# Attention outputs turned through DRAM instead of on TensorE, and the row maximum turned in the score banks

### Which function is being tuned?

```python
q = split_heads(jnp.einsum('bgc,oc->bgo', x, Wq))
k = split_heads(jnp.einsum('bgc,oc->bgo', x, Wk))
v = split_heads(jnp.einsum('bgc,oc->bgo', x, Wv))
attn = jnp.einsum('bhqd,bhkd->bhqk', q, k) * scale
attn = jax.nn.softmax(attn, axis=-1)
o = jnp.einsum('bhqk,bhkd->bhqd', attn, v)
o = o.transpose(0, 2, 1, 3).reshape(B, G, C)
out = jnp.einsum('bgc,oc->bgo', o, Wp) + bp
```

### Which lines change?

The "out" and "turn" steps go away. A head's raw sums (128 rows of 512) are stored to DRAM; the denominators are read back as 128 x 16, inverted by VectorE at slot 4 of the next head, stored, and read back spread over the head's 16 channel rows, while the sums themselves are read back by channel. GpSimd multiplies the two once every eight heads, in four pieces. The "product" steps take their operand from there, three slots apart, and their statistics follow two slots later, one tile a slot. The "top" transpose moves into the ring of three score banks, and ScalarE instead of VectorE copies it out. The values of a head, which GpSimd copied out of a whole batch's rows, now come by a DMA for each head, 16 float32 of each token. Two more max steps run ahead of the first slot, and the first top transpose comes after all of them.

```diff
-    AHEAD = 12
+    AHEAD = 14
+    PRODUCT_AT, PRODUCT_EVERY = 9, 3
+    STATS_AFTER = 2
...
-        for n in range(HEADS - 1):
-            beside[(n + 1) * TB + 1].append(("out", n, 0))
...
+                at = (b + 1) * H * TB + PRODUCT_AT + PRODUCT_EVERY * j
+                wide[at].append(("product", b, j))
+                for i in range(GT):
+                    stats[at + STATS_AFTER + i].append(b * TB + j * GT + i)
...
+    UNITS = [("turn", 0, 0)] + [("score", 0, q) for q in range(GB)]
+    for g in range(SLOTS):
+        UNITS += [("score", g + 1, q) for q in range(GB) if g + 1 < SLOTS] + [("turn", n, 0) for n in TURNS[g]]
...
-            def load_v(b):
-                sp.dma_start(v_all[:, :, :], v_rows[b].rearrange("(t p) d -> p t d", p=P)).then_inc(v_loaded, 16)
+            def load_v(n):
+                if n >= 2:
+                    pv_summed.ready(sp, (n - 1) * TB - 1)
+                hd = n % H
+                sp.dma_start(vh[:, n % 2, :, 0:HD], v_rows[n // H].rearrange("(t p) d -> p t d", p=P)[:, :, hd * HD:(hd + 1) * HD]
+                             ).then_inc(v_loaded[n % 2], 16)
...
+            def store_out(n):
+                o_copied.ready(sp, n)
+                sp.dma_start(o_rows[n], o_raw[:, n % 2, :]).then_inc(o_stored, 16)
+
+            def load_out(n):
+                rows = o_rows[n].rearrange("(q r) t -> r q t", q=GB)
+                sp.wait_ge(o_stored, (n + 1) * 16)
+                sp.dma_start(den[:, :], rows[HD].rearrange("q (a j) -> q a j", j=TB)).then_inc(den_loaded, 16)
+                den_inverted.ready(sp, n)
+                sp.dma_start(den_rows[n].rearrange("(p j) -> p j", j=TB), rden[:, :]).then_inc(den_stored, 16)
...
+                sp.dma_start(oT[at:at + HD, (n % H) // (H // C), :].rearrange("p (q t) -> p q t", q=GB), rows[0:HD]
+                             ).then_inc(o_loaded, 16)
+                sp.wait_ge(den_stored, (n + 1) * 16)
+                sp.dma_start(over[at:at + HD, :], den_rows[n:n + 1].broadcast_to([HD, N])).then_inc(o_loaded, 16)
...
             for n in range(HEADS):
+                if n >= 1:
+                    store_out(n - 1)
+                    load_out(n - 1)
                 if n + 3 < HEADS:
                     load_max(n + 3)
                 if n + 1 < HEADS:
                     load_top(n + 1)
                 if n + 2 < HEADS:
                     load_scores(n + 2)
-                if n % H == H - 2 and n + 2 < HEADS:
-                    vh_ready.ready(sp, n + 1)
-                    load_v(n // H + 1)
+                    load_v(n + 2)
+            store_out(HEADS - 1)
+            load_out(HEADS - 1)
...
+            def invert(n):
+                dve.wait_ge(den_loaded, (n + 1) * 16)
+                den_inverted.done(dve.reciprocal(rden[:, :], den[:, :]))
...
-                for one in BESIDE[g]:
+                for one in WIDE[g]:
                     step(*one)
+                if g >= TB and g % TB == 4:
+                    invert(g // TB - 1)
...
+            def normalise(half):
+                pool.wait_ge(o_loaded, (half + 1) * (H // C) * 32)
+                for q in range(GB):
+                    some = oT[:, half % C, q * GN:(q + 1) * GN]
+                    o_normed.done(pool.tensor_tensor(some, some, over[:, q * GN:(q + 1) * GN], ALU.mult))
...
+                if kind == "turn":
+                    if g >= 2:
+                        act.wait_ge(top_in, (g - 1) * 32)
+                    units_out.done(act.activation(topT[:, g % 2, :], ps[0:2 * TB, u % S_BANKS, 0:P], ACT.Copy))
+                    continue
...
+            def turn(n):
+                u = UNIT["turn", n, 0]
+                top_paired.ready(pe, n)
+                free_bank(u)
+                units_in.done(pe.transpose(ps[0:2 * TB, u % S_BANKS, 0:P], top_pair[:, :, :].rearrange("p a t -> p (a t)"),
+                                           core.ident[:, :]))
...
                 weigh(g)
                 if g + 1 < SLOTS:
                     score(g + 1, GB - 1)
+                for n in TURNS[g]:
+                    turn(n)
                 for one in steps[1:]:
                     step(*one)
```

More of the change, by code:

```diff
@@ L1058, in attention1 @@
     nc, d = core.nc, core.dram
+    o_rows = nc.dram_tensor("o_rows", (B * H, P, GN), F32, kind="Internal").ap()
+    den_rows = nc.dram_tensor("den_rows", (B * H, N), F32, kind="Internal").ap()
     HEADS = B * H
@@ L1068, in attention1 @@
     S_BANKS = 3
+    PRODUCT_AT, PRODUCT_EVERY = 9, 3
+    STATS_AFTER = 2
     def plan():
-        beside = [[] for _ in range(SLOTS)]
+        wide, turns, stats = ([[] for _ in range(SLOTS)] for _ in range(3))
         for k in range(PROLOGUE, HEADS * HALVES):
-            beside[(k - PROLOGUE) // 2].append(("max", k // HALVES, k % HALVES))
+            wide[(k - PROLOGUE) // 2].append(("max", k // HALVES, k % HALVES))
             if k % HALVES == HALVES - 1:
-                beside[(k - PROLOGUE) // 2 + TOP_AFTER].append(("top", k // HALVES, 0))
-        for n in range(HEADS - 1):
-            beside[(n + 1) * TB + 1].append(("out", n, 0))
+                turns[(k - PROLOGUE) // 2 + TOP_AFTER].append(k // HALVES)
         for b in range(B - 1):
             for j in range(GB):
-                for i, kind in enumerate(("turn", "product")):
-                    beside[(b + 1) * H * TB + 2 + 2 * j + i].append((kind, b * H + H - 1, j))
+                at = (b + 1) * H * TB + PRODUCT_AT + PRODUCT_EVERY * j
+                wide[at].append(("product", b, j))
+                for i in range(GT):
+                    stats[at + STATS_AFTER + i].append(b * TB + j * GT + i)
         first = [("max", k // HALVES, k % HALVES) for k in range(PROLOGUE)]
[L1085 to L1090, removed]
+        last = [("product", B - 1, j) for j in range(GB)]
+        return first, wide, turns, stats, last
+    FIRST, WIDE, TURNS, STATS, LAST_STEPS = plan()
+    NUMBER = {step: i for i, step in enumerate(FIRST + sum(WIDE, []) + LAST_STEPS)}
+    UNITS = [("turn", 0, 0)] + [("score", 0, q) for q in range(GB)]
+    for g in range(SLOTS):
+        UNITS += [("score", g + 1, q) for q in range(GB) if g + 1 < SLOTS] + [("turn", n, 0) for n in TURNS[g]]
+    UNIT = {unit: u for u, unit in enumerate(UNITS)}
     with ExitStack() as ctx:
@@ L1098, in attention1 @@
         bp_row, bp3 = sb("bp_row", [3, D]), sb("bp3", [3, B, D], BF16)
-        v_all = sb("v_all", [P, TB, D])
         qs = sb("qs", [P, RING, N], BF16)
@@ L1109, in attention1 @@
         topT = sb("topT", [2 * TB, 2, P], BF16)
-        o_raw = sb("o_raw", [P, GN])
+        o_raw = sb("o_raw", [P, 2, GN])
+        den = sb("den", [P, TB])
         rden = sb("rden", [P, TB])
-        oT = sb("oT", [P, GT, C, P])
+        oT = sb("oT", [P, C, N])
+        over = sb("over", [P, N])
         prob = sb("prob", [P, 2, GB, GN])
[L1114 to L1120, removed]
+        bp_all, bp_hi, bp_rest = sb("bp_all", [3, B, D]), sb("bp_hi", [3, B, D], BF16), sb("bp_rest", [3, B, D])
+        loaded, o_sem, ready, gated, top_in, o_stored, den_loaded, den_stored, o_loaded, var_ready, std_ready = (
+            sem(n) for n in ("loaded", "order", "ready", "gated", "top_in", "o_stored", "den_loaded", "den_stored", "o_loaded",
+                             "var_ready", "std_ready"))
         s_loaded = [sem(f"s_loaded{r}") for r in range(RING)]
         m_loaded = [sem(f"m_loaded{r}") for r in range(RING)]
-        vh_ready, step_filled, step_read, top_ready, top_paired, top_kept, scores, probs, pv_summed, o_copied = (
-            tiles(n) for n in ("vh_ready", "step_filled", "step_read", "top_ready", "top_paired", "top_kept", "scores", "probs",
-                               "pv_summed", "o_copied"))
+        v_loaded = [sem(f"v_loaded{r}") for r in range(2)]
+        step_filled, step_read, top_ready, top_paired, units_in, units_out, pv_summed, o_copied, den_inverted, o_normed = (
+            tiles(n) for n in ("step_filled", "step_read", "top_ready", "top_paired", "units_in", "units_out", "pv_summed",
+                               "o_copied", "den_inverted", "o_normed"))
         ps = core.ps
@@ L1143, in load_scores @@
                 if n >= RING:
-                    scores.ready(sp, (n - RING) * TB * GB + TB * GB - 1)
+                    units_in.ready(sp, UNIT["score", (n - RING) * TB + TB - 1, GB - 1])
                 q, k = part(0, n), part(1, n)
@@ L1164, in load_top @@
             def load_top(n):
-                top_kept.ready(sp, n)
+                units_out.ready(sp, UNIT["turn", n, 0])
                 for i in range(2):
@@ L1168, in load_top @@
                                  topT[i * TB:(i + 1) * TB, n % 2, :]).then_inc(top_in, 16)
+            def store_out(n):
[7 more added lines that the diff above has]
+                sp.dma_start(den_rows[n].rearrange("(p j) -> p j", j=TB), rden[:, :]).then_inc(den_stored, 16)
+                at = (n % (H // C)) * HD
+                if n >= H // C:
```

(105 more changed lines are left out.)

### Where does the old version spend its time?

The page is one execution under the profiler, slowest core; times in us unless marked ns, Lnnn a source line. Parts: engine busy times, 40 slices in busy tenths (PEclk is TensorE's granted clock), DMA queues, the critical chain, the costliest instruction groups (busy, mean ns, idle before and its releaser), DMA issues. The chain is left out here.

```text
span 4687.7 us, 63522 instructions
## 1 busy us (share of the span) xinstructions
PE 4159.2 (89%) x21692; PEld 1489.3 (32%) x21692; DVE 3784.1 (81%) x4823; ACT 2937.6 (63%) x5561; POOL 526.5 (11%) x656
## 2 busy tenths in 40 slices
PE   7776659789999999999999999999999998499999
PEld 4544225322222232222223222223222222255555
DVE  6766775688888878888887888887888883799998
ACT  4433657467777757777775777775777776233333
POOL 1222324200000000000000000000000000133332
PEclk9887669889999999999999999999999999699999
DMA  3000004511101111111020011111110100000000
GB/s 109 0 1 0 0 7 165 163 34 35 39 32 40 34 47 35 35 35 38 31 59 26 32 39 34 35 36 44 35 38 31 41 28 7 20 15 14 14 15 15
DMA packets 102809, 171.05 MB, mean 36 GB/s; under 512 B 16635, under 2 KB 76801, under 8 KB 102532
## 3 DMA queue, kind: packets, MB, share of 16 engines
q1 hardware_dynamic: 102532, 167.54, 11.0%
HBM read 125.02 MB, written 41.94 MB: 36 GB/s over the span
## 5 line engine op out<-in xcount | busy, mean ns | idle before, releaser
L1203 DVE TENSOR_REDUCE a_halves<-ps 128x1 f32<-128x1024 f32 x2048 | 2422.1, 1220 | 433.7 <-PE ps L1320 430.7
L1297 ACT ACTIVATE a_prob<-ps 128x512 f32<-128x512 f32 x4096 | 2214.6, 599 | 795.8 <-PE ps L1353 695.7
L1353 PE MATMUL ps<-a_qs,a_ks 98*128 98x512 bf16 x4096 | 1263.2, 385 | 17.3 <-ACT a_prob L1297 5.0
L1364 PE MATMUL ps<-a_prob,a_vh 128*32 128x512 f32 x8192 | 1091.9, 605 | 0.7 <-ACT a_prob L1297 0.7
L1320 PE MATMUL ps<-a_km,a_qm 48*128 48x512 bf16 x4096 | 676.5, 389 | 166.4 <-DVE a_halves L1203 141.4
L1353 PEld LDWEIGHTS ps<-a_qs,a_ks 98*128 98x128 bf16 x4096 | 325.4, 97 | 1295.0 <-ACT a_prob L1297 947.2
L1676 PE MATMUL ps<-f_w_gu,f_xT 128*128 128x512 f32 (+1 forms) x768 | 331.7, 569 | 32.3 <-ACT f_xT L1521 32.3
L1320 PEld LDWEIGHTS ps<-a_km,a_qm 48*128 48x128 bf16 x4096 | 177.3, 93 | 553.9 <-DVE a_halves L1203 277.2
L1364 PEld LDWEIGHTS ps<-a_prob,a_vh 128*32 128x32 f32 x8192 | 161.3, 108 | 412.9 <-issue 411.1
L1267 POOL CAST a_top_hi<-a_top 128x16 bf16<-128x16 f32 x64 | 12.6, 197 | 1957.0 <-DVE a_top L1207 1957.0
L1540 ACT ACTIVATE f_hT<-ps 128x512 f32<-128x512 f32 x64 | 38.2, 597 | 284.1 <-PE ps L1687 284.1
(11 more groups left out here) (205 smaller groups left out, 3697.6 us busy)
## 6 DMA issues: line engine op xcount, KB each, us to landing
qk_parts<-p_parts SPq DMA_DIRECT2D x64, 384.0 KB, 2.9
a_qm<-qk_parts SPq DMA_DIRECT2D x128, 128.0 KB
a_km<-qk_parts SPq DMA_DIRECT2D x128, 128.0 KB
a_qs<-qk_parts SPq DMA_DIRECT2D x64, 192.0 KB
a_ks<-qk_parts SPq DMA_DIRECT2D x64, 192.0 KB
x<-in_L_attn_x SPq DMA_DIRECT2D x4, 2048.0 KB, 14.8
v_rows<-p_v SPq DMA_DIRECT2D x16, 512.0 KB, 3.8
a_qm<-qk_parts SPq DMA_DIRECT2D x128, 64.0 KB
```

The lines of the kernel that those rows point to most:

```text
L1203: ins = dve.tensor_reduce(halves[:, n % 2, index // 2, index % 2:index % 2 + 1], wide, AX_X, ALU.max)
L1297: probs.done(act.activation(prob[:, t % 2, q, :], ps[:, m % S_BANKS, :], ACT.Exp, scale=0.25))
L1353: scores.done(pe.matmul(ps[:, m % S_BANKS, :], ks[0:ROWS + 2, n % RING, t * P:(t + 1) * P], qs[0:ROWS + 2, n % RING, q * GN:(q + 1) * GN], ...
L1364: ins = pe.matmul(ps[32 * q:32 * q + 32, 3, :], vh[:, n % 2, t, :], prob[:, t % 2, q, :], start=(t == 0), stop=(t == TB - 1))
```

### How long did it take before?

| what | value |
|---|---|
| median time of 3 runs | 4686.04 us (4680.25 to 4688.05) |
| profiled execution: its own time, its span | 4689.49 us, 4687.7 us |
| PE, DVE, ACT, POOL busy over the span | 4159.2, 3784.1, 2937.6, 526.5 us |
| stretch 2000 to 3000 us: PE, DVE, ACT, POOL busy | 951.87, 839.57, 748.47, 21.15 us |
| same stretch: granted TensorE clock, DMA share | 1.00, 0.11 |
| 3960 to 4000 us (end of the attention): PE busy, clock | 29.84 us, 0.83 |
| copies of a head's sums, first to last of 64 | 1010.1 to 3956.0 us |
| topT to its place by DMA, issue to landing, median | 2.6 us |

### What happened to the run time?

Faster: a run takes 3.4% less time than it did.

The changed kernel took 4525.95 us (median; 4523.38 to 4526.76) against 4687.05 us before: a ratio of 0.9657, 95% interval 0.964 to 0.9674, or 161 us less.

The account below looks back on a forecast made before the run. TensorE's serial order was taken to set the attention's pace. Savings of 174 us, less costs of 25, 5, 10 and 15 us, gave 120 us less than 4687.05 us: 4565 us, range 4490 to 4690.

Parts of the forecast that it names:

- 174 us, 59 of transposes and 115 of waits: Attention loop and batch ends: removing extra pair-ring steps saves 59 us of TensorE transposes and about 115 us of bank waits.
- At most one exponential, about 0.4 us for each head, or 25 us: Top transpose in the score ring: it must wait for a score bank, costing 25 us in all.
- About 10 us net: Tail: four DMA trips in a row and one GpSimd piece cost about 10 us net of the removed turns.
- About 5 us: Start of attention: the first top transpose is exposed ahead of slot 0, costing about 5 us.
- Some 15 us for late denominators: Attention loop: an allowance of some 15 us for denominators arriving after VectorE wants them.
- the strongest way to slower: Store queues behind 2048-piece value loads; denominators some 6 us late 63 times, about 380 us, time 4945 us; slower 0.17.
- about 55 us were allowed: Costs set against the gain: 25 us score-bank waits, 5 us first transpose, 10 us tail, 15 us late denominators.
- the 4.7 us a head: Attention before the change: heads every 46.8 us against 42.1 us for sixteen quiet slots, some 300 us in all.

### Why was the prediction right?

**The main cause of the measured gain** is that two extra steps a head left the alternating pair of PSUM bank pairs that TensorE fills and VectorE empties. With the denominators inverted two slots later, so that they are there in time, the changed kernel took 4496.5 us; with two such steps put back as well (the turn of the maximum, and four idle transposes at the place of the old output step) it took 4669.2 us: 172.7 us for the two, with 20 us left to the kernel before. The price is mostly not the step's own work. An extra step takes one of the two pairs out of its turn, so that a max step soon needs the pair that VectorE has only begun to read, and TensorE, which works in order, waits until it is read: 1.11 us in one instance. Ahead of max steps TensorE waited 122.0 us in all before, 32.9 us after. Four transposes cost about 0.43 us where they were put into a score bank, and 1.50 us where they were a step of the pair ring (by the slot that holds them); that VectorE did 0.67 us or 0.15 us in this step changed nothing (the slot took 4.11 us both times).

**The gain was said to be 174 us, 59 of transposes and 115 of waits.** The prediction counted these for three things: the output step and the maximum's step of every head, and the transposes at the end of every batch. The sum came near: 172.7 us for the two steps of every head alone, and some 15 us more in the loop for all the rest. The split did not hold, and that its errors nearly cancelled is luck. The transposes of the output step had been counted at their busy time, 0.66 us a head or 42 us; placed where nothing waits they take 0.43 us, 27 us in all (the run with four such transposes a head in a score bank was 18 us longer). The ring took more than its visible wait: 1.50 - 0.43 = 1.07 us for the output step, of which the trace shows 0.73 us as a wait, and 172.7 - 27 = 146 us for both steps, where 115 us had been counted.

**"At most one exponential, about 0.4 us for each head, or 25 us" for the turn in the score bank** was too dear. The slot with the turn took 2.73 us against 2.62 us, 0.11 us or 7 us in all; no wait for a bank is to be seen. ScalarE, idle for 548 us ahead of its exponentials between 1000 and 4000 us, emptied its banks soon enough.

**"About 10 us net" for the tail** (what follows the last copy) had the wrong sign: the tail became 5 us shorter. The four DMA trips and the first piece on GpSimd did keep TensorE waiting for 11.2 us. What the term undervalued was the old tail, in which each projection waited for a transpose, a copy and the statistics on VectorE (2.95 us of wait at a time, in three of the four); now four projections follow each other without a gap and the statistics come after.

**"About 5 us" for the first top transpose** was not seen: from TensorE's first max step to the first copy of a head's sums it took 100.7 us (909.7 to 1010.4 us) instead of 101.2 us (908.9 to 1010.1 us).

**"Some 15 us for late denominators"** was too low; with the inversion two slots later the kernel is 29 us faster. What the prediction called the strongest way to slower named this very wait, with 6 us a head. The load of the values took 11.3 us, not 14.8 us, and VectorE waited about 0.6 us, in 37 of the heads. The mechanism was real, and its size was that of a small loss. That the store is late because it queues behind the values' load is argued from the order in the trace (the last two stores, with no such load ahead, landed in 2.0 us instead of 11.5 us), not tested by exchanging the two.

So the removed steps gave somewhat more than was reckoned, and the costs were set too high: about 55 us were allowed, and the only one of size that was measured is the 29 us of the denominators. With the shorter tail and the 15 us in the loop that neither extra step brought back (by the copies 2930.9 us with both steps back, against 2945.9 us before) the terms come to 172.7 + 15 + 5 - 29 = 164 us; 161 us were measured, and 120 us forecast.

The batch ends gave more than these 15 us. From the 16th copy to the 18th, the 32nd to the 34th and the 48th to the 50th it took 121.6 us each time before (the first from 1692.2 to 1813.8 us) and 113.5 us with both steps back (1693.8 to 1807.3 us), 24 us less in all; the other heads together were 9 us slower. At the batch ends the transposes of whole token rows are gone and the projections stand apart; no run separates the two. Before, each of these stretches took 30.7 us more than two heads inside a batch (45.4 us each), 92 us in all: the 4.7 us a head that the prediction found above sixteen quiet slots is an average with these in it.

### What carries over to other kernels?

In a ring of two buffers that one engine fills in a fixed order, an odd step can cost about one reading by the consumer on top of its own work (here 1.07 us for the output step's transposes and 1.27 us for the maximum's, where a reading takes 1.22 us); put such steps into a ring whose consumer has idle time, or take them off the engine. Count an instruction's cost by when the next one starts, not by its busy time. When work goes round by DMA, place its first consumer by the measured arrival: a wait of VectorE of about 0.6 us, in 37 of 63 heads, was 29 us of the path together with what followed from it, and moving one instruction by two slots took it away.

### What did the runs show of the hardware?

**A load of 2048 pieces held up the issue behind it.** The DMA issues of the kernel after (count, size of each, median us to landing):

```profile
o_rows<-a_o_raw SPq DMA_DIRECT2D x64, 256.0 KB, 11.5
...
x<-in_L_attn_x SPq DMA_DIRECT2D x4, 2048.0 KB, 14.8
...
a_vh<-v_rows SPq DMA_DIRECT2D x64, 128.0 KB, 11.3
a_oT<-o_rows SPq DMA_DIRECT2D x64, 128.0 KB, 3.2
```

The same 128 KB land in 11.3 us as 2048 pieces of 64 bytes (`a_vh`) and in 3.2 us as rows of 2 KB (`a_oT`); 2 MB as 2048 pieces of 1 KB (`x`) take 14.8 us. So here the number of pieces weighs more than the bytes. The loads of the values were each issued behind six loads of score operands, and what that adds to the 11.3 us was not measured. The store issued behind the pieces occupied the queue's engine for 9.8 us (median) and landed after 11.5 us; the last two, which have no such load ahead of them, took 0.34 and 0.35 us and landed after 2.0 us. It is not a matter of the store: in the kernel before, a load of score operands issued behind the 2048 pieces of 1 KB of a batch's values held the engine for 15.67 us, and the next of its kind 0.67 us:

```profile
916.99 0.74 SPq L1139 DMA_DIRECT2D a_v_all<-v_rows  x1
917.77 15.67 SPq L1146 DMA_DIRECT2D a_qs<-qk_parts  x1
933.49 0.67 SPq L1147 DMA_DIRECT2D a_qs<-qk_parts  x1
```

The Trainium skill, "DMA: Bandwidth & Descriptors", section "Anatomy of one DMA — SWDGE (gpsimd) path", gives for DMAs issued by GpSimd a fixed cost of about 2.0 us and a part by bytes, and says that many descriptors can be emitted before their number is felt. The DMAs here are issued by SyncE, which that section does not treat: the last two stores took about its fixed cost (2.0 us), but the load of 2048 pieces took 11.3 us, so the rule does not carry over to it.

**TensorE's clock was at its lower level after a wait.** In the tail TensorE idled 11.2 us for GpSimd, and its granted clock, 1.00 from 3790 to 3800 us, was 0.50 in the first 4.6 us after that, the lower of its two levels (1.2 GHz); from 3819 us on it was 1.00 again (2.4 GHz). Stretches of the kernel after: length, busy time and count by engine, then the clock, DMA share and GB/s:

```profile
3811.90:3816.50 4.60, 4.53 (x10) 2.54 (x10) 0.00 (x0) 0.00 (x0) 3.60 (x3) 0.50 0.00 0
3819.00:3835.00 16.00, 16.00 (x64) 9.66 (x63) 3.67 (x3) 0.00 (x0) 0.00 (x0) 1.00 0.00 0
```

Four projection matmuls took 2.04 us at the lower level and 1.13 us at the higher. The old tail shows the same: after a wait of 2.95 us its granted clock was 0.50 from 3980.5 to 3987.2 us, and four projection matmuls took 2.05 to 2.08 us.
